# An LSTM's two sequences, run half a step apart

### Which function is being tuned?

```python
def _lstm_last(Wih, Whh, bih, bhh, xs):
    bias = bih + bhh
    def step(carry, x_t):
        h, c = carry
        g = x_t @ Wih.T + h @ Whh.T + bias
        i, f, gg, o = jnp.split(g, 4, axis=-1)
        c = jax.nn.sigmoid(f) * c + jax.nn.sigmoid(i) * jnp.tanh(gg)
        h = jax.nn.sigmoid(o) * jnp.tanh(c)
        return ((h, c), None)
    ...
for p in range(1, MAX_SKIP + 1):
    nw = Tv // p
    wins = h[:, :nw * p, :].reshape(Bv * nw, p, Hd)
    last = _lstm_last(Wih[p - 1], Whh[p - 1], bih[p - 1], bhh[p - 1], wins)
    idx = jnp.arange(nw) * p + (p - 1)
    h = h.at[:, idx, :].set(last.reshape(Bv, nw, Hd))
...
x = _layernorm(x + h)
```

### Which lines change?

Sequence 1 now runs half a step behind sequence 0 on all three engines: its inputs stand between the states of the two. In classes 2 and 3 the later inputs of sequence 0 (two and three steps) are one set of float32r parts per gate, and all inputs of sequence 1, the first included, come from runs, which one copy fills at the end of the class before. Each input product now waits for its own gate's read of the bank. The class sums and statistics are placed anew among the steps. In the third layer's end, the statistics of sequence 1's second half stand behind the low part of sequence 0.

```diff
@@ operands
-        runs = spare[:, 0:run_end].rearrange("p (u s n) -> p u s n", u=OWN, s=SKIPS)
+        runs = spare[:, 0:SKIPS * RUN].rearrange("p (s n) -> p s n", s=SKIPS)
+        newest = spare[:, SKIPS * RUN:SKIPS * RUN + OWN * P].rearrange("p (u n) -> p u n", u=OWN)
...
-        MERGED = {(2, 1): (1, 2, 0), (3, 0): (2, 3, 2 * P), (3, 1): (2, 3, 2 * P)}
+        STEPS_ALL = [(p, st) for p in range(SKIPS) for st in range(p + 1)]
         def merged(u, p, st):
-            return (p, u) in MERGED and st >= MERGED[p, u][0]
+            return u == 0 and p > 1 and st > 0
@@ ScalarE
+            gates(0, 0, 0, GATES)
+            cell_tanh(0, 0)
+            for k, (p, st) in enumerate(STEPS_ALL):
+                follows = k + 1 < len(STEPS_ALL)
+                gates(1, k, 0, 2)
+                if st == p and p in (1, 2):
+                    high(p + 1)
+                gates(1, k, 2, GATES)
+                if follows:
+                    gates(0, k + 1, 0, 2 if k else 1)
+                cell_tanh(1, k)
+                if follows:
+                    gates(0, k + 1, 2 if k else 1, GATES)
+                    cell_tanh(0, k + 1)
@@ VectorE
             third_input(0)
-            attended_stats(1)
+            attended_stats(1, (0,))
             third_low(0)
+            attended_stats(1, (1,))
             third_input(1)
...
+            def low(p):
+                dve.wait_ge(s["r_hi"], p - 1)
+                dve.tensor_tensor(in_steps(runl, p, 1), windows(0, p, 1), in_steps(runh, p, 1).bitcast(F32),
+                                  ALU.subtract).then_inc(s["r_lo"], 1)
+            def spread(p):
+                dve.wait_ge(lstm["h"][1], STEP0[p])
+                dve.tensor_copy(runs[:, 0:p + 1, 0:NW[p]], windows(1, p, 0)).then_inc(s["r_run"], 1)
...
+            candidate(0, 0)
+            new_state(0, 0)
+            last = SKIPS - 1
+            for k, (p, st) in enumerate(STEPS_ALL):
+                follows = k + 1 < len(STEPS_ALL)
+                ends = st == p and p in (1, 2)
+                candidate(1, k)
+                if (p, st) == (last, 0):
+                    class_sum(1)
+                if ends:
+                    low(p + 1)
+                cell(1, k)
+                if follows and k:
+                    candidate(0, k + 1)
+                if (p, st) == (last, 3):
+                    class_shift(1)
+                new_state(1, k)
+                if follows and not k:
+                    candidate(0, k + 1)
+                if ends:
+                    if p + 1 == last:
+                        class_sum(0)
+                    spread(p + 1)
+                if follows:
+                    cell(0, k + 1)
+                    if (p, st) == (last, 1):
+                        class_moments(0)
+                    if (p, st) == (last, 2):
+                        class_moments(1)
+                    new_state(0, k + 1)
+                if (p, st) == (last, 0):
+                    class_stats(0)
+                if (p, st) == (last, 1):
+                    class_epsilon(0)
+                    class_stats(1)
+                if (p, st) == (last, 2):
+                    class_epsilon(1)
+                    class_shift(0)
@@ TensorE
+            def first_inputs(u, p):
...
+                elif p == 1 or u == 0:
+                    pe.wait_ge(lstm["h"][u], STEP0[p])
+                else:
+                    pe.wait_ge(s["r_run"], p - 1)
+                taken = runs[:, 0, 0:NW[p]] if u and p > 1 else window(u, p, 0)
...
+            def after_reads(u, p, st):
+                if st > 1:
+                    for n, gt in enumerate(ORDER):
+                        pe.wait_ge(lstm["act"][u], gates_before(p, st - 1) + n + 1)
+                        yield gt
+                    return
+                if p < SKIPS - 1:
+                    yield 1
+                for n, gt in enumerate(FIRST):
+                    pe.wait_ge(lstm["act"][u], gates_before(p, 0) + n + 1)
+                    yield gt
+                if p == SKIPS - 1:
+                    pe.wait_ge(s["z_sum"], u + 1)
+                    yield 1
+            def inputs(u, p, st):
+                taken = runs[:, st, 0:NW[p]] if p > 1 else window(u, p, st)
+                for gt in after_reads(u, p, st):
+                    pe.matmul(gate(u, gt, p, st), LW[:, p, 0, gt * P:(gt + 1) * P], taken, start=True, stop=False)
+            def merged_inputs(p):
+                n = NW[p]
+                pe.wait_ge(s["lw_lo"], p)
+                pe.wait_ge(s["r_lo"], p - 1)
+                for gt in after_reads(0, p, 1):
+                    wh, wl = (LWp[p][:, k, gt * P:(gt + 1) * P] for k in range(2))
+                    dst, hi, lo = ps[:, gt, n:(p + 1) * n], runh[:, n:(p + 1) * n], runl[:, n:(p + 1) * n]
+                    pe.matmul(dst, wh, hi, start=True, stop=False)
+                    pe.matmul(dst, wl, hi, start=False, stop=False)
+                    pe.matmul(dst, wh, lo, start=False, stop=True)
...
             for p in range(SKIPS):
-                for u in range(OWN):
-                    inputs(u, p, 0)
-                if p == 1:
-                    for u in range(OWN):
-                        inputs(u, 1, 1)
-                    for u in range(OWN):
-                        states(u, 1, 1)
-                if p == 2:
-                    inputs(0, 2, 1)
-                    later_inputs(1, 2)
-                    states(0, 2, 1)
-                    states(1, 2, 1)
-                    inputs(0, 2, 2)
-                    states(0, 2, 2)
-                    states(1, 2, 2)
-                if p == 3:
-                    for u in range(OWN):
-                        inputs(u, 3, 1)
-                    for u in range(OWN):
-                        states(u, 3, 1)
-                    for u in range(OWN):
-                        later_inputs(u, 3)
-                        states(u, 3, 2)
-                    for u in range(OWN):
-                        states(u, 3, 3)
+                first_inputs(0, p)
+                if p == SKIPS - 1:
+                    turn_classes(0)
+                if p > 1:
+                    merged_inputs(p)
+                elif p:
+                    inputs(0, p, 1)
+                first_inputs(1, p)
+                if p == SKIPS - 1:
+                    turn_classes(1)
+                for st in range(1, p + 1):
+                    states(0, p, st)
+                    inputs(1, p, st)
+                    states(1, p, st)
```

More of the change, by code:

```diff
@@ L274, in build @@
         LWp = {2: LWi[:, 0], 3: LWi[:, 1]}
-        runh, runl = zh, zl
+        runh, runl = zh[:, 0, :], zl[:, 0, :]
         ga, cc, ig, tc, state = wide[:, :, 0:GATES, :], x2T, qT, vs, yb
@@ L297, in build @@
             t_lo t_cp t_bm t_bmc k_hi k_lo k_agg k_cp k_w0 k_h1 k_z k_zh k_zl k_h2 k_h3 k_h3l lw_b
-            lw_hi lw_lo r_hi r_lo ld_x3c z_tc z_sum z_tr z_st z_ag z_ve z_rs z_nb z_ap y_ap st_out""".split()
+            lw_hi lw_lo r_hi r_lo r_run ld_x3c z_tc z_sum z_tr z_st z_ag z_ve z_rs z_nb z_ap y_ap st_out""".split()
         s = {n: sem(n) for n in S_NAMES}
@@ L303, in build @@
         lstm = {n: [sem(f"lstm_{n}{u}") for u in range(2)]
-                for n in ("mm", "act", "ig", "fc", "c", "tc", "h", "runs")}
+                for n in ("mm", "act", "ig", "fc", "c", "tc", "h")}
         def rows4(v):
@@ L333, in gates_before, with in_steps, windows @@
             return len(ORDER) * (STEP0[p] + st) - (p + (st > 0))
-        MERGED = {(2, 1): (1, 2, 0), (3, 0): (2, 3, 2 * P), (3, 1): (2, 3, 2 * P)}
-        PARTED = tuple(MERGED)
+        STEPS_ALL = [(p, st) for p in range(SKIPS) for st in range(p + 1)]
         def merged(u, p, st):
-            return (p, u) in MERGED and st >= MERGED[p, u][0]
+            return u == 0 and p > 1 and st > 0
         def gate(u, gt, p, st=0):
-            a, _, base = MERGED[p, u] if merged(u, p, st) else (st, st, 0)
-            return ps[:, GATES * u + gt, base + (st - a) * NW[p]:base + (st - a + 1) * NW[p]]
+            a = st * NW[p] if merged(u, p, st) else 0
+            return ps[:, GATES * u + gt, a:a + NW[p]]
         def window(u, p, st):
             return H3[:, u, st:st + (NW[p] - 1) * (p + 1) + 1:p + 1]
[L351 to L362, removed]
+        def in_steps(v, p, a):
+            return v[:, a * NW[p]:(p + 1) * NW[p]].rearrange("p (s n) -> p s n", n=NW[p])
+        def windows(u, p, a):
+            return H3[:, u, 0:NW[p] * (p + 1)].rearrange("p (n s) -> p s n", s=p + 1)[:, a:, :]
         POWERBANK, FCBANK, BIASBANK, TURNBANK = (6, 6, 6, 1), (3, 4), (1, 2), (2, 4, 7, 0)
@@ L797, in _ @@
             act.wait_ge(s["lw_b"], 1)
[L798 to L830, removed]
@@ new lines, in gates, with cell_tanh @@
+            def gates(u, k, a, z):
+                p, st = STEPS_ALL[k]
+                for n, gt in list(enumerate(ORDER if st else FIRST))[a:z]:
+                    act.wait_ge(lstm["mm"][u], gates_before(p, st) + n + 1)
```

(203 more changed lines are left out.)

### Where does the old version spend its time?

One profiled execution on the slowest core, in us unless ns is written; L12 is line 12 of the kernel. 1 busy time (PEld: TensorE's weight loads), 2 busy tenths in 40 slices (PEclk: granted clock), 3 DMA queues, 4 the chain that ended last, 5 costly groups with the idle time before them and its releaser, 6 DMA issues.

```text
span 506.9 us, 6551 instructions; the slowest of 8 cores (506.5 to 507.4 us)
## 1 busy us (share of the span) xinstructions
PE 491.7 (97%) x2342; PEld 408.7 (81%) x2342; DVE 301.8 (60%) x819; ACT 223.5 (44%) x466; POOL 36.2 (7%) x67
## 2 busy tenths in 40 slices
PE   6999999999999999999999999999999999999995
PEld 5788999899899898898998987788875456777894
DVE  6868545454565454654545678666666457843575
ACT  6633222212162121432222414685558975366774
POOL 0000000000120000300001101100001002200003
PEclk9999999999999999999999999999999999999999
DMA  8403121101101122022000000014004000010001
GB/s 174 140 21 64 41 43 41 43 1 43 41 1 45 39 41 45 0 43 41 0 2 0 1 0 2 1 35 133 1 1 103 0 1 2 1 41 3 1 0 42
DMA packets 15344, 16.17 MB, mean 32 GB/s; under 512 B 1104, under 2 KB 10960, under 8 KB 15312
## 3 DMA queue, kind: packets, MB, share of 16 engines
q1 hardware_dynamic: 15312, 15.76, 13.4%
HBM read 14.70 MB, written 0.52 MB: 30 GB/s over the span
## 4 chain that ended last, share of the span: by engine, by line
PE 87%; DVE 6%; ACT 3%; issue 1%; DMA 1%; POOL 1%; SPq 0%; POOLq 0%; DVEq 0%; ACTq 0%
PE banks L1542 16%; PE banks L1543 16%; PE banks L1544 16%; PE banks L1784 5%; PE banks L1674 5%; PE banks L1676 5%; PE banks L1675 5%; PE banks L1571 4%; PE banks L1939 3%; ACT wide L805 2%; PE banks L1537 1%; DMA adj_rows<-in_adj 1%; PE banks L1824 1%; PE banks L1883 1%; PE banks L1983 1%
## 5 line engine op out<-in xcount | busy, mean ns | idle before, releaser
L1544 PE MATMUL banks<-Eh,Vl 128*128 128x384 f32 x192 | 64.3, 335 | 0.0
L1542 PE MATMUL banks<-Eh,Vh 128*128 128x384 f32 x192 | 64.3, 335 | 0.0
L1543 PE MATMUL banks<-El,Vh 128*128 128x384 f32 x192 | 64.2, 335 | 0.0
L1544 PE MATMUL banks<-Mh,xl 128*128 128x512 f32 x128 | 50.1, 391 | 0.0
L1542 PE MATMUL banks<-Mh,xh 128*128 128x512 f32 x128 | 50.1, 391 | 0.0
L1543 PE MATMUL banks<-Ml,xh 128*128 128x512 f32 x128 | 50.0, 391 | 0.0
L1020 DVE TENSOR_TENSOR S<-banks,Cb 128x256 f32<-128x256 f32 x64 | 27.1, 423 | 37.3 <-PE banks L1544 37.3
L517 ACT ACTIVATE S2h<-S 128x512 fp32r<-128x512 f32 (+1 forms) x19 | 10.7, 565 | 80.5 <-DVE xn L1022 80.5
L579 ACT ACTIVATE xn<-xn,znm,zrs 128x128 f32<-128x128 f32 x64 | 26.4, 484 | 34.6 <-DVE znm L995 34.6
L517 ACT ACTIVATE Vh<-banks 128x512 fp32r<-128x512 f32 x32 | 19.2, 599 | 45.5 <-PE banks L1544 45.5
L836 DVE TENSOR_TENSOR Vl<-banks,Vh 128x512 fp32r<-128x512 f32 x32 | 22.1, 691 | 27.7 <-ACT Vh L517 27.7
(11 more groups left out here) (266 smaller groups left out, 1064.8 us busy)
## 6 DMA issues: line engine op xcount, KB each, us to landing
xs<-in_x SPq DMA_DIRECT2D x16, 256.0 KB, 2.9
xsT<-in_xT SPq DMA_DIRECT2D x16, 256.0 KB, 4.5
LW<-in_lw SPq DMA_DIRECT2D x4, 512.0 KB, 7.6
adj_rows<-in_adj SPq DMA_DIRECT2D x4, 256.0 KB, 4.9
adjT<-in_adjT SPq DMA_DIRECT2D x1, 1024.0 KB, 10.2
adjm<-in_adj SPq DMA_DIRECT2D x1, 1024.0 KB, 6.8
spare<-xn SPq DMA_DIRECT2D x16, 32.0 KB, 1.8
early<-in_later SPq DMA_DIRECT2D x1, 384.0 KB, 9.4
```

The source lines that it names most:

```text
L1542: pe.matmul(dst, lh, rh, start=(k == 0), stop=False)
L1543: pe.matmul(dst, lh, rl, start=False, stop=False)
L1544: mm = pe.matmul(dst, ll, rh, start=False, stop=(k == len(pairs) - 1))
```

### How long did it take before?

| what | us |
|---|---|
| time, median of 3 runs (lowest to highest) | 509.66 (509.19 to 509.68) |
| the profiled execution's own time | 509.6 |
| its span on the page (eight cores: 506.5 to 507.4) | 506.9 |
| TensorE busy, share of the span | 491.7 (97%) |
| VectorE busy | 301.8 (60%) |
| ScalarE busy | 223.5 (44%) |
| first cell activation to last new state, core 3 | 457.90 to 502.19 |
| of it class p = 3, from its first input product | 485.53 to 502.19 |

### What was predicted before the run?

TensorE was taken to limit the LSTM. Gains of about 1.5 us (reads), 0.5 (first class) and 0.5 (in front), less some 0.8 (last class), made net 1.7 us: 508.0 us predicted, between 506.7 and 509.4 us.

### Did it help?

Change in run time: -0.37%.

The changed kernel takes 507.87 us, median of seven runs, against 509.66 us before: 1.79 us less; the ratio is given as 0.9963 with a 95% interval of 0.9953 to 0.9973.

The account below looks back on a forecast made before the run.

Parts of the forecast that it names:

- Cheaper input reads: TensorE in the LSTM: input products read from runs instead of strides and float32r parts remove about 1.5 us of work.
- The first class: End of the first LSTM class: sequence 0's cell tanh no longer stands behind sequence 1's gate, gaining about 0.5 us.
- The second class: Second LSTM class: the prediction's sum held no gain or loss for it.
- The third class: Third LSTM class: one sequence's first inputs, now read from runs, save TensorE 3 x 0.21 us.
- The part in front of the LSTM: Ahead of the LSTM: half of sequence 1's statistics moves behind sequence 0's low part; 0.94 us on the chain, 0.5 credited.
- The pace of the last class: Last LSTM class: about 3.3 us a step, losing about 0.4 us in each of three steps, some 0.8 us net.
- The wait of ScalarE for VectorE: Last LSTM class: each cell tanh of sequence 0 blocks ScalarE for an estimated 0.4 us until VectorE has its cell.
- The end: After the last state product: the prediction's sum held no gain or loss for it.
- The way to the other side: Two class ends: run copy and two part operations delay both sequences by over 1 us, giving 510.8 us; slower had 0.10.

### Why was the prediction right in sum, and where its terms were wrong?

The main cause: with sequence 1 half a step behind sequence 0 on ScalarE and VectorE too, TensorE, which limits the LSTM, waits less for new states. The four classes became 2.61 us shorter, 39.98 us in place of 42.59, and 1.95 us of that is idle time of TensorE that went. With ScalarE and VectorE (and the class sums, statistics and shifts that VectorE does among the steps) set back to the same step, and TensorE's order and the inputs left as changed, the four classes took 44.34 us and the kernel 510.89 us. So the half step on the two other engines is worth 4.36 us in the four classes, and TensorE's new order and inputs without it cost 1.75 us there.

They lose alone because the orders of the engines then no longer fit: ScalarE, in step, has two gates of sequence 1 ahead of sequence 0's cell tanh, and TensorE does the states for these gates only behind sequence 1's inputs. ScalarE waited 0.22 to 0.65 us for them in each step of the last class, and TensorE then 0.57 to 0.68 us for the new state. This is read from the trace; no run moved that cell tanh alone. Half a step apart on all three engines, the wait in the last class was 0.29 and 0.36 us at the weight loads of sequence 0's states. The half step with the old inputs was not run, nor were the new inputs with all three engines in step, so what the layout of the inputs adds, beyond the one part below, stays open.

The prediction was 508.0 us and the kernel took 507.87, a gain of 1.7 us forecast and 1.79 us found, but the sum came out partly by luck, since errors cancelled. Step by step:

- Cheaper input reads, from runs (contiguous copies) in place of strides, put at 1.5 us, were sized too high. With sequence 1's first inputs read in strides again the stages were 0.60 us longer. The difference per product was 0.13 us in the third class ((1.35 - 0.96) / 3) and 0.22 us in the fourth, not 0.21 and 0.30. The lengths of whole groups, with their modelled ends, had been taken for the time that a product takes from TensorE; in the profile before, the distances between starts give 0.20 and 0.26 us. The rest is that a group behind a wait takes about 0.1 us longer: three strided products took 1.45 us there behind a wait and 1.35 us without one, three from runs 0.96 us behind a wait and, at 0.144 us a pass, 0.86 us without. And in the third class the wait for the copy that fills the runs, 0.30 us idle and 0.47 us by the starts, took more than the 0.39 us that the reads won, a cost that the sum left out.
- The first class, put at 0.5 us because sequence 0's cell tanh no longer stands behind a gate of sequence 1: 0.49 us measured, and by that mechanism, since the wait for the new state fell from 0.67 to 0.18 us and was 0.67 us again with ScalarE and VectorE in step.
- The second class, whose products are the same, has no term in the sum. This step failed: the class became 0.85 us shorter. TensorE's idle 0.50 us at its end went, and its busy span fell by 0.35 us. The idle time stood in the profile before, 0.50 us ahead of the third class's first product; the prediction counted TensorE's work there and asked who waits for the last new state at the first class's end alone.
- The third class was put at 0.63 us, all from cheap first inputs, and gave 1.30 us without them: with strided reads it was even 0.08 us shorter. TensorE's idle time fell by 0.56 us and its busy time by 0.74.
- The part in front of the LSTM, where half of sequence 1's statistics moved behind sequence 0's low part, credited with 0.5 us of 0.94: 0.23 us, shown by undoing it alone. The reason given for the discount, the high parts of sequence 1, fits the changed chain of waits, which runs on through the statistics to them.
- The pace of the last class, forecast at about 3.3 us a step, was 3.37 us between two steps of sequence 0. The class as a whole kept its length (14.96 and 14.99 us) although the first inputs alone are worth 0.68 us in it, so on balance about 0.7 us went back there where 0.8 was forecast. The wait of ScalarE for VectorE ahead of a cell tanh of sequence 0, estimated at 0.4 us, was 0.49 to 0.50 us in three steps.
- The end was not in the sum. The shift of sequence 0's class rows, the small VectorE instruction that hands GpSimd the offsets to scale them with, moved behind a later new state, so GpSimd began to scale those rows 0.4 us after the last state product's end, where it had begun 4.6 us ahead of it; its queue then ran into the end with one gap of 0.30 us, and 1.04 us of the gain went back (1.31 lost, 0.27 regained). With that one instruction placed about 1.4 us earlier the kernel took 506.6 us. Moving the other shift behind the blocked last state freed the state by 1.30 us and did not bring the end sooner: the queue was the limit, not the state.
- The way to the other side, the copy into runs and the two part operations holding up both sequences by over 1 us at two class ends, with 510.8 us in sum, did not come: TensorE stood idle for the copy at one of them, for 0.30 us, and at the other not at all.

Gains forecast too high (reads, front) and a loss not seen stood against gains not seen in the second and third class.

### What carries over to other kernels?

When a limiting engine serves two recurrent chains in order, set the chains half a step apart on every engine that they share; here the new order of one engine alone, the others in step, made the kernel slower. Look for waits at the end of each stage, not only at the work inside it, and count the wait for a copy against the reads that it makes cheaper. Whenever an order is changed, follow the small instructions that feed a slow engine at the end, and compare when that engine's queue begins, not only when the main chain ends. Take the cost of one operation from the distance between starts, not from a group's length, and from a group that did not wait.

### What did the runs show of the hardware that was not expected?

A pass of a float32 product (one of the two that each product takes) cost the same at three strides, although the number of columns differs by a factor of two; the windows span about the same 512 elements. It took 0.226 us for 256 columns at stride 2 (eight passes from 462.80 to 464.61 in the changed kernel), 1.35 / 6 = 0.225 us for 170 columns at stride 3 and 0.225 us for 128 at stride 4. Read in a run it took 0.215 us for 256 columns (eight passes from 465.97 to 467.69), 0.96 / 6 = 0.160 us for 170 (behind a wait; 0.144 in the eight from 477.06 to 478.21) and 0.113 us for 128.

```profile
462.80 1.97 PE L1952 MATMUL banks<-H,LW 128*128 128x256 f32 x8
464.61 1.52 PE L1926 MATMUL banks<-H,LW 128*128 128x256 f32 x6
465.97 1.89 PE L1971 MATMUL banks<-yb,LW 128*128 128x256 f32 x8
467.69 1.97 PE L1952 MATMUL banks<-H,LW 128*128 128x256 f32 x8
...
477.06 1.32 PE L1952 MATMUL banks<-spare,LW 128*128 128x170 f32 x8
478.21 2.47 PE L1971 MATMUL banks<-yb,LW 128*128 128x170 f32 x16
```

So here stride 2 cost 5% more than a run, and reading a copy in a run instead saves more the larger the stride. That the span sets the cost above stride 2 fits these numbers but is not shown, as no window here spans another number of elements. The Trainium skill, "SBUF — State Buffer", in its note on cachelines in the section "Door 1: The DMA port swizzle", says that at least two accesses should fall into each line of 16 bytes for full bandwidth. These numbers agree: four-byte elements at stride 2 still put two into a line, those at stride 4 one. The same note puts the stride that is still free at four float32 elements; there the measurement differs, 0.225 us at stride 4 against 0.113 us from a run, and it decides. The copy that fills the runs took 0.83 us for 510 elements at stride 3 and 0.62 us for 512 at stride 4; why is open.
